# Hot edges sorted by source block and by group of three target blocks, in a fused graph network and expert kernel on one core

### What is the reference?

```python
dst = minimum((3125 * uniform(key, (50000,)) ** 2.0).astype(int32), 99999)

def _L0_gnn_ref(x, W, bias, edge_row, edge_col, edge_val):
    h = x @ W
    msgs = h[edge_col] * edge_val[:, None]
    agg = segment_sum(msgs, edge_row, num_segments=3125)
    return agg + bias

x = x + _L0_gnn_ref(_layernorm(x), L0_gnn_W, L0_gnn_bias, src, dst, edge_weight)
x = x + _L0_ffn_ref(_layernorm(x)[None], ...)[0]          # top 2 of 8 experts
x = x + _L1_gnn_ref(_layernorm(x), stack([src, dst]), edge_weight, ...)   # three layers
x = x + _L1_ffn_ref(_layernorm(x)[None], ...)[0]          # shared and top 2 of 8 experts
```

### What was edited?

Hot edges get 50 buckets in place of 25: the block of `src` times one of two groups of 375 targets, each padded to pairs of tiles. With the 25 cold ones there are 75 buckets, counted and ranked in two sets of 50 and 25. A hot tile's targets are 375 columns wide, all by ScalarE (the first pass writes the tile, the second rewrites it in place); its product covers three blocks, and the products run by pairs in four banks of PSUM from a ring of eight tiles. `A_hot` is laid out as `[P, 3, 2 * N]`. In `stage_prepare` the owners' table is made ahead of the permutation, `A_hot` is zeroed by two DMAs issued by ScalarE in place of two memsets by GpSimd, the permutation and the table cover 560 columns in place of 592, and the bias of the first graph product is no longer added there but block by block beside the dense product.

```diff
-QUAD = 4
-HR = 4 * QUAD
-BY_ACT = 560
-EB = 2 * NT
+GROUP = 3
+GROUPS = HOT // GROUP
+WIDE = GROUP * P
+HR = 16
+RING = 8
+OCTET = 8
+BY_ACT = 8
+EB = (1 + GROUPS) * NT
+SET = 50
+SETS = [(b, min(SET, EB - b)) for b in range(0, EB, SET)]
...
-                g.memset(hot_room[:, lent:], 0.0).then_inc(s_zero, 1)
+                g.memset(pg.slots[:, FILLED:, :], 0.0).then_inc(s_zero, 1)
...
-                pool.wait_ge(s_took, EB)
-                g.memset(hot_room[:, 0:lent], 0.0).then_inc(s_zero, 1)
-                pool.wait_ge(s_zero, 2)
...
-                step(v.tensor_scalar(row_f[:], pay[:, :, 2], float(HOT * P), float(NT), ALU.is_lt, ALU.mult))
-                step(v.tensor_tensor(bucket[:], blk[:], row_f[:], ALU.add))
+                dst_f = pay[:, :, 2]
+                step(v.tensor_scalar(row_f[:], dst_f, float(WIDE), None, ALU.is_lt))
+                for g in range(1, GROUPS):
+                    step(v.scalar_tensor_tensor(row_f[:], dst_f, float((g + 1) * WIDE), row_f[:], ALU.is_lt, ALU.add))
+                step(v.scalar_tensor_tensor(bucket[:], row_f[:], float(NT), blk[:], ALU.mult, ALU.add))
                 for b in range(EB):
                     v.tensor_scalar(oh[:, b, :], bucket[:], float(b), None, ALU.is_equal).then_inc(s_oh, 1)
-
-                dve.wait_ge(s_count, 1)
-                step(v.tensor_copy(counts[:], column_counts))
-                step(v.tensor_tensor_scan(upto[:], counts[:], counts[:], 0.0, ALU.add, ALU.max))
-                v.tensor_scalar(totals[:], pg.ident[0:EB, 0:EB], upto[0:EB, EJ - 1:EJ], None, ALU.mult
-                                ).then_inc(tot_ready, 1)
+                step(v.tensor_scalar(blk[:], row_f[:], -float(WIDE), float(HOT * P), ALU.mult, ALU.add))
+                step(v.scalar_tensor_tensor(blk[:], row_f[:], 0.0, blk[:], ALU.is_gt, ALU.mult))
+                step(v.tensor_tensor(dst_f, dst_f, blk[:], ALU.subtract))
+
+                for s, (first, n) in enumerate(SETS):
+                    dve.wait_ge(s_count, s + 1)
+                    step(v.tensor_copy(counts[:, s, :], column_counts(s)))
+                    step(v.tensor_tensor_scan(upto[:, s, :], counts[:, s, :], counts[:, s, :], 0.0, ALU.add, ALU.max))
+                    v.tensor_scalar(totals[:, s, :], pg.ident[0:SET, 0:SET], upto[0:SET, s, EJ - 1:EJ], None, ALU.mult
+                                    ).then_inc(tot_ready, 1)
                 dve.wait_ge(tot_done, 1)
                 tile_starts(nc, step, buf, EB, split=(NT, ROUND))
...
+                for s, (first, n) in enumerate(SETS):
+                    v.tensor_scalar(later[0:n, s, :], perm.tile_row[0:n, :].rearrange("p (t u) -> p t u", u=PAIR)[:, :, 0],
+                                    starts[0:n, s:s + 1], None, ALU.is_ge).then_inc(s_later, 1)
                 dve.wait_ge(s_oh, EB)
                 for b in range(EB):
...
                 perm.prepare(step, pay, SCATTERED)
-                perm.vector(dve, step, slot_f, place_f, SCATTERED)
-                perm.unpack(step)
-                step(v.tensor_scalar(later[:], perm.tile_row[0:EB, :].rearrange("p (t u) -> p t u", u=PAIR)[:, :, 0],
-                                     starts[0:EB, 0:1], None, ALU.is_ge))
...
-                dve.wait_ge(norm.s_xn, NT)
-                dve.wait_ge(ld_w, 32)
-                v.tensor_tensor(pg.X[:], pg.X[:], bias[:].unsqueeze(1).to_broadcast([P, NT, D]),
-                                ALU.add).then_inc(s_bias, 1)
-                dve.wait_ge(s_bias, 1)
+                perm.vector(dve, step, slot_f, place_f, SCATTERED)
+                perm.unpack(step)
                 dve.wait_ge(s_back, 16)
...
+                pe.wait_ge(s_later, len(SETS))
+                pe.wait_ge(s_took, EB)
+                for s, (first, n) in enumerate(SETS):
+                    last = nc.tensor.matmul(ps_own, pg.ones[0:n, :], later[0:n, s, :], start=(s == 0),
+                                            stop=(s == len(SETS) - 1))
+                last.then_inc(s_own, 1)
...
+                act.wait_ge(s_took, EB)
+                act.dma_start(hot_room[:, rest:].rearrange("p (a c) -> p a c", c=zeros),
+                              zero[0:P, :].unsqueeze(1).to_broadcast([P, room // zeros, zeros])).then_inc(s_wiped, 16)
+                act.dma_start(hot_room[:, 0:rest], zero[0:P, 0:rest]).then_inc(s_wiped, 16)
                 perm.scalar(act)
                 norm.stored(act)
...
                             either_list(i)
 
-        def block_psum(q):
-            b = 4 + q % 2 * 2
-            return pg.ps[0:P, b:b + 2, :].rearrange("p b (d q) -> p (b d) q", q=128)[:, 0:HOT, 0:P]
-
-        def stage_hot(act, first, i):
-
-            act.wait_ge(s_src, i * HR + HR)
-            act.wait_ge(s_dst, i * HR + HR)
-            nc.scalar.copy(key[:, :, 0:2], pg.slots[:, pg.tiles_at(first + i * HR, HR), 0:2]).then_inc(s_key, 1)
-            nc.scalar.activation(key[:, :, 2], pg.slots[:, pg.tiles_at(first + i * HR, HR), 2],
-                                 ACT.Copy, scale=-1.0).then_inc(s_neg, 1)
-
-        def targets(act, i, q):
-
-            act.wait_ge(s_neg, i + 1)
-            for k in range(q * QUAD, (q + 1) * QUAD, PAIR):
+        def block_psum(h):
+            return pg.ps[0:P, 4 + h % 4, :].rearrange("p (d q) -> p d q", q=128)[:, 0:GROUP, 0:P]
+
+        def by_act(k):
+            return k // OCTET * BY_ACT + min(k % OCTET, BY_ACT)
+
+        def key_of(k):
+            return key[:, k // OCTET, k % OCTET, :]
+
+        def stage_hot(act, first, i, c):
+
+            act.wait_ge(s_src, i * HR + OCTET * (c + 1))
+            act.wait_ge(s_dst, i * by_act(HR) + BY_ACT * (c + 1))
+            cols = pg.tiles_at(first + i * HR + c * OCTET, OCTET)
+            at = key[:, c, :, :]
+            nc.scalar.copy(at[:, :, 0:2], pg.slots[:, cols, 0:2]).then_inc(s_key, 1)
+            nc.scalar.activation(at[:, :, 2], pg.slots[:, cols, 2], ACT.Copy, scale=-1.0).then_inc(s_key, 1)
+
+        def targets(act, first, i, h):
+
+            c, mine = h * PAIR // OCTET, [k for k in (PAIR * h, PAIR * h + 1) if k % OCTET < BY_ACT]
+            act.wait_ge(s_key, i * (2 * OCTETS) + 2 * (c + 1))
+            act.wait_ge(s_mm, i * HP + (h + 1))
+            for k in mine:
+                nc.scalar.activation(T[:, k % RING, :], pg.hot_col[:], ACT.Abs,
+                                     bias=key_of(k)[:, 2:3]).then_inc(s_away, 1)
+            for k in mine:
+                act.wait_ge(s_away, i * by_act(HR) + (by_act(k) + 1))
+                nc.scalar.activation(T[:, k % RING, :], T[:, k % RING, :], ACT.Relu, bias=pg.ones[:, 0:1],
+                                     scale=-1.0).then_inc(s_dst, 1)
+            if PAIR * h % OCTET == 0:
+                stage_hot(act, first, i + (c + 1) // OCTETS, (c + 1) % OCTETS)
+
+        def sources(dve, i, h):
+
+            dve.wait_ge(s_key, i * (2 * OCTETS) + 2 * (h * PAIR // OCTET + 1))
+            dve.wait_ge(s_mm, i * HP + (h + 1))
+            for k in (PAIR * h, PAIR * h + 1):
+                if k % OCTET >= BY_ACT:
+                    nc.vector.tensor_scalar(T[:, k % RING, :], pg.hot_col[:], key_of(k)[:, 2:3], 0.0,
+                                            ALU.add, ALU.is_equal)
+                nc.vector.tensor_scalar(S[:, k % RING, :], pg.col[:, 0:P], key_of(k)[:, 0:1], key_of(k)[:, 1:2],
+                                        ALU.is_equal, ALU.mult).then_inc(s_src, 1)
+
+        def hot_product(pe, i, h):
+            pe.wait_ge(s_add, i * HP + (h + 1))
+            pe.wait_ge(s_src, i * HR + (HR + PAIR * (h + 1)))
+            pe.wait_ge(s_dst, i * by_act(HR) + (by_act(HR) + by_act(PAIR * (h + 1))))
+            for d in range(GROUP):
                 for u in range(PAIR):
-                    act.wait_ge(s_dst, i * HR + (k + u + HR - PAIR + 1))
-                    nc.scalar.activation(away[:, u, :], hot_col[:, 0:BY_ACT], ACT.Abs,
-                                         bias=key[:, k + u, 2:3]).then_inc(s_away, 1)
-                if k == q * QUAD:
-                    act.wait_ge(s_mm, i * Q + (q + 1))
-                for u in range(PAIR):
-                    act.wait_ge(s_away, i * HR + (k + u + 1))
-                    nc.scalar.activation(T[:, k + u, 0:BY_ACT], away[:, u, :], ACT.Relu, bias=pg.ones[:, 0:1],
-                                         scale=-1.0).then_inc(s_dst, 1)
-
-        def sources(dve, i, q):
-            if q == 0:
-                dve.wait_ge(s_key, i + 1)
-                dve.wait_ge(s_neg, i + 1)
-            dve.wait_ge(s_mm, i * Q + (q + 1))
-            for k in range(q * QUAD, (q + 1) * QUAD):
-                nc.vector.tensor_scalar(T[:, k, BY_ACT:], hot_col[:, BY_ACT:], key[:, k, 2:3], 0.0,
-                                        ALU.add, ALU.is_equal)
-                nc.vector.tensor_scalar(S[:, k, :], pg.col[:, 0:P], key[:, k, 0:1], key[:, k, 1:2],
-                                        ALU.is_equal, ALU.mult).then_inc(s_src, 1)
-
```

(136 more changed lines are left out.)

145 lines of the change are left out of this document (69 added, 76 removed).

### What did one profiled run look like?

One profiled execution on the slowest core, in us unless ns is written; L12 is line 12 of the kernel. 1 busy time (PEld: TensorE's weight loads), 2 busy tenths in 40 slices (PEclk: granted clock), 3 DMA queues, 4 the chain that ended last, 5 costly groups with the idle time before them and its releaser, 6 DMA issues. The chain is left out here.

```text
span 2884.4 us, 53139 instructions
## 1 busy us (share of the span) xinstructions
PE 2395.0 (83%) x14872; PEld 2162.1 (75%) x14872; DVE 1294.5 (45%) x3702; ACT 982.9 (34%) x2702; POOL 1285.4 (45%) x1342
## 2 busy tenths in 40 slices
PE   5999589999995967677657877577876899999999
PEld 3899589999885754677636776367764799999988
DVE  7799766666534434344343443433434532100121
ACT  5888487878201224000030000310002423333322
POOL 2677665555101444677715777247772011111041
PEclk9999789999985988899878898689997699999999
DMA  3100032222112973433313333133331369999922
GB/s 87 36 4 4 26 90 74 74 78 70 26 39 78 341 249 101 121 105 104 105 24 115 104 104 105 22 114 105 105 105 35 91 226 325 330 326 325 303 81 62
DMA packets 239350, 347.49 MB, mean 120 GB/s; under 512 B 56495, under 2 KB 188544, under 8 KB 238848
## 3 DMA queue, kind: packets, MB, share of 16 engines
q1 hardware_dynamic: 175886, 195.90, 21.2%
q0 software_dynamic: 60096, 146.92, 18.9%
q10 hardware_dynamic: 3250, 3.20, 0.4%
HBM read 306.74 MB, written 38.69 MB: 120 GB/s over the span
## 5 line engine op out<-in xcount | busy, mean ns | idle before, releaser
L815 POOL DMA_INDIRECT z_or_messages<-h_rows,agg_idx x672 | 637.7, 949 | 315.7 <-issue 190.7
L846 PE MATMUL ps<-z_or_messages 128*128 128x125 f32 x2688 | 384.0, 304 | 192.6 <-DMA z_or_messages<-h_rows,agg_idx 95.5
L846 PEld LDWEIGHTS ps<-z_or_messages 128*128 128x128 f32 x2688 | 363.3, 216 | 215.3 <-DVE h_features L873 113.7
L788 ACT CAST agg_idx<-slots 128x4 int32 x232 | 45.6, 196 | 941.8 <-PE ps L846 451.4
L1476 POOL DMA_INDIRECT moe_room<-h_rows,moe_inverse x112 | 105.8, 945 | 556.3 <-PE ps L1566 392.6
L873 DVE TENSOR_TENSOR h_features<-h_features,ps 128x250 f32 x336 | 139.2, 414 | 403.0 <-PE ps L846 334.8
L972 PEld LDWEIGHTS ps<-hot_sources,hot_targets 128*125 128x125 f32 x2688 | 304.0, 190 | 3.4
L972 PE MATMUL ps<-hot_sources,hot_targets 128*125 128x125 f32 x2688 | 303.9, 273 | 0.0
L815 POOL DMA_INDIRECT agg_room<-h_rows,agg_idx x224 | 212.4, 948 | 171.3 <-ACT agg_key L789 107.8
L1735 ACT ACTIVATE moe_room<-ps,moe_b 128x128 f32<-128x128 f32 x560 | 162.7, 367 | 366.1 <-PE ps L1578 366.1
L1578 PE MATMUL ps<-moe_room 128*128 128x128 f32 x2240 | 272.6, 278 | 8.7 <-DVE moe_room L1787 5.0
(11 more groups left out here) (310 smaller groups left out, 3498.8 us busy)
## 6 DMA issues: line engine op xcount, KB each, us to landing
moe_room<-in_L_ffn_W1p_dram SPq DMA_DIRECT2D x56, 1024.0 KB, 7.4
moe_room<-in_L_ffn_W2p_dram SPq DMA_DIRECT2D x56, 1024.0 KB, 7.9
moe_room<-in_L_ffn_w_dram SPq DMA_DIRECT2D x112, 256.0 KB, 4.6
expert_out<-moe_room SPq DMA_DIRECT2D x112, 128.0 KB, 7.0
z_or_messages<-h_rows,agg_idx POOLq DMA_INDIRECT x672, 2.8
h_rows<-moe_xn SPq DMA_DIRECT2D x10, 625.0 KB
h_rows<-layer_rows SPq DMA_DIRECT2D x48, 128.0 KB
agg_room<-h_rows,agg_idx POOLq DMA_INDIRECT x224, 2.8
```

The costliest lines, as they stand in the source:

```text
L815: self.pg.nc.gpsimd.indirect_dma_start(self.G[:, k, :], None, self.pg.H, bass.IndirectOffsetOnAxis(ap=self.idx[:, k:k + 1], axis=0)).then_ ...
L846: last = nc.tensor.matmul(out[:, c, :], self.G[:, k, c * 128:(c + 1) * 128], self.S[:, k, :], start=(u == 0), stop=(u == PAIR - 1))
```

### How fast was the old version?

| | |
|---|---|
| time, median of 3 | 2883.25 us (2882.66 to 2887.0) |
| profiled execution | 2886.4 us, its span 2884.4 us |
| granted TensorE clock, mean | 0.909 |
| busy | PE 2395.0 us (83%), PEld 2162.1, DVE 1294.5, POOL 1285.4, ACT 982.9 |
| first stage (`stage_prepare`) | 0 to about 354 us |
| lists of `stage_aggregate_nodes` | about 358 to 766 us; L972 x2688 busy 303.9 us, L840 x448 busy 109.8 us |
| dense product of that stage, L1093 | x300, busy 67.4 us |
| cold gathers of that stage, L815 | x224, busy 212.4 us on POOL |
| hot targets by ScalarE, L945 and L951 | x224 each, busy 157.3 and 156.9 us |

### What did the forecast say?

In the lists GpSimd's gathers were to set the pace in place of TensorE, at 5.2 us a quarter. The sum was 2883 - 47 (lists) + 23 (sort) = 2859, given as 2861 us, range 2832 to 2888.

### Did it help?

The edit cost 5.0% of the run time.

The changed kernel takes 3028.99 us (median of 4, 3028.57 to 3030.24) against 2883.45 us before (median of 4): a ratio of 1.0503, with a 95% interval of 1.0485 to 1.0521. It is 5% slower, where a gain was forecast. Its profiled execution spans 3026.9 us, with a mean granted clock of 0.882.

A forecast was written before the change was run, and what follows sets the result against it.

The forecast's parts named there:

- a shorter list stage (-47 us): Lists of the first graph product: 392 us before, 345 us after, so 47 us saved.
- a longer sort (+23 us): First stage: ranks of 25 more buckets cost 22 us, one-hots, counts, bases and owners about 11; scatters end about 23 later.
- GpSimd then sets the pace; I take 5.2 us a quarter.: Lists: four gathers on GpSimd take 5.0 us a quarter, TensorE about 4.5, ScalarE 4.3 to 5.0; 5.2 us taken.
- the sum had 345: New lists: 56 quarters at 5.2 us are 291 us, plus 32 for two more hot rounds and 22 for the clock.
- the sum put the old lists at 392 us: Lists before the change: bound by TensorE, about 7.0 us a quarter, 56 quarters making about 392 us.
- 22 us for a lower clock: New lists: a TensorE no longer always busy may be granted a lower clock at times, costing 22 us.
- The zeroing DMA slows the scatters.: First stage: the DMA zeroing `A_hot` slows the scatters; part of the 2900 us case, with no size of its own.
- the sentence on the other side: Passes and hand-over hold a list quarter at 6.0 us (45 us more) while zeroing slows scatters: 2900 us; slower 0.14.
- The shorter permutation is off the path.: First stage: it ends with the last scatter at 336 us, so the shorter permutation and early owners gain nothing.
- The scatters start, and end, about 23 us later.: First stage: with the longer sort ahead of them, the scatters both start and end about 23 us later.

### Why was the prediction wrong?

The forecast was 2861 us, a gain of 0.8% by adding a shorter list stage (-47 us) to a longer sort (+23 us). The kernel took 3029 us. **Its main loss is that VectorE's loop over the lists came to lie in its program where every turn fetches code again**: with 64 one-element memsets put ahead of it, and nothing else changed, the kernel took 2924.7 us, 104 us less. The second is the pair of new zeroing DMAs, which kept ScalarE from its permutation for 119.9 us: with both cut at partition 112 the kernel took 2965.8 us, 63 us less. With both repaired the kernel took 2861.0 us, 1.0% less than the kernel before (ratio 0.9896, 0.9871 to 0.9920). So the step that failed is what the sum left out: it had no term for the place of VectorE's code, and none for ScalarE standing behind its own DMAs.

- **"GpSimd then sets the pace; I take 5.2 us a quarter."** Right only once the code was moved: quarters of 5.1 to 5.3 us, with TensorE waiting for the gather and GpSimd starting one every 1.25 us. As delivered a round took 26.2 us, 6.5 a quarter, since VectorE stopped for about 8 us in each. With the code moved the lists took 344.4 us; the sum had 345. The gain is 63 us and not the 47 forecast because the sum put the old lists at 392 us (56 quarters) where they took 407.1 with their start and end. The 345 held 22 us for a lower clock; the granted clock was 0.95 in the new lists against 0.98 in the old ones, and no run shows what that cost.
- **The loop's place.** No step priced it. From the lists to the dense product the changed kernel fetched 102 packets of instructions against 5, and 5 again with the code moved. At each turn VectorE stood 1.7 to 3.9 us ahead of the loop's branch and 3.3 to 4.7 us behind it, waiting for no other engine. The empty turns, which the loop makes behind the last round because it turns a fixed number of times, pay the same: they kept the dense product waiting 49.1 us against 6.7 before and 8.1 with the code moved. That it is the place and not the new loop was shown in the kernel before: with 86 such memsets it fetched 78 packets more and lost 22 us, with 41 it lost nothing. By the Trainium skill, Runtime: NRT & Kernel Launch, section "Instruction fetch mechanics", such an engine has two pages of 256 instructions in reach, and a branch out of them waits for a fetch. The five placements run (both kernels, the changed one with 64 more, the one before with 41 and with 86 more) fit that rule if an instruction with two waits takes two places and 42 to 79 places stand ahead of what was counted. The page size is the skill's; the constant was fitted, and the count of two places was adopted after the shift by 41 had changed nothing, so only the shift by 86 tested it. (In one round VectorE's trace has 23 rows that do nothing but wait in the changed kernel and 13 before.)
- **Why fetches cost the kernel before nothing in its lists.** With 86 memsets ahead it stood 3.1 to 3.6 us at each turn, not about 8. And there a quarter lasts 6.97 us on TensorE, one-hot sources are made a whole round (16 tiles) ahead, and VectorE had waits of up to 3 us to give. In the changed kernel a quarter needs 5.1 us and the ring holds 8 tiles, two quarters, so a pause of 8 us reaches TensorE. How much of it is the shorter stop and how much the slack is not shown: a longer ring was not tried, nor an 8 us stop in the kernel before.
- **"The zeroing DMA slows the scatters."** It stood only in the sentence on the other side, as a slowing of the scatters. There are two, issued by ScalarE ahead of the permutation, and the issue of the small second one lasted while the large first one moved: 118.6 us at 78 GB/s and a DMA share of 0.34. Cut into 112 and 13 partitions they kept ScalarE for 42.1 us in all, 34.3 of them while the large part moved at 221 GB/s and 0.98. With GpSimd's memsets put back the kernel took 2972.5 us.
- **"The shorter permutation is off the path."** True before, false after: held back by 120 us, the permutation ended 53 us behind the last scatter and set the end of the stage.
- **"The scatters start, and end, about 23 us later."** They started 23.4 us later (107.7 against 84.3). But with both repairs they still ended 47 us later (382.1 against 335.2): 274 us from first to last against 251 before and 259 with GpSimd's memsets put back. So about 15 us go with the zeroing traffic, nearly all in the first 32 of the 192 scatters (57.6 us against 43.4 with memsets). The other 8 us are in every variant of the changed kernel, memsets or DMAs, as 22.0 us for 16 scatters against 21.0 before; their cause is open. About 7 us came back behind them, where the last memset and the bias had stood. So the first stage of the repaired kernel is 39.9 us longer, not 23.
- **The total of the repaired kernel, by spans:** +39.9 (first stage) - 62.6 (lists) + 1.4 (gap) - 1.5 (rest) = -22.8 us, as the spans of 2861.6 and 2884.4 us have it. That the forecast of 2861 us meets this kernel is in part luck, two errors that cancel: the first stage was 17 us worse than forecast, and the old lists were 15 us longer than the sum had them. It is also not the kernel that was forecast.

### What carries over to other kernels?

Price a new transfer by how many DMA engines its slowest dimension gives it: 125 partitions kept ScalarE for 119.9 us where 112 and 13 kept it for 42.1. And look at what the same engine issues next: here it was the small DMA behind the large one that stood. In a kernel with loops, look at the instruction queue of the profile after every change to an engine's program: many packets inside a loop, or pauses with no releaser at its turn, suggest that the place or the length of the code is what changed, and a few dozen instructions put ahead of it can test that. Such pauses may cost nothing until a change takes the slack away: stops of 3.1 to 3.6 us a turn were free in the kernel before, with its ring of 16 tiles and quarters of 6.97 us.

### What did the runs show of the hardware?

- A DMA of 8250 runs of 1120 bytes was issued by ScalarE in 0.96 us, but the next one on the same queue, 125 runs of 1080 bytes, took 118.6 us to issue, while the first was moved. With the first on more DMA engines the second took 34.3 us.
- The same loop on VectorE stopped for about 8 us a turn at one place in the program; 64 instructions later none of its branches cost over 0.3 us. In the kernel before a shift by 86 gave 3.1 to 3.6 us a turn and one by 41 none.
- Empty turns of a loop are not free when its body is out of reach: 22 us in the kernel before with its code moved, 41 us in the changed one.
- A comparison on VectorE of 125x400 elements took 9.2 us, ending 0.3 us behind a GpSimd memset of 7.5 us; with no memset beside it, and one arithmetic step less, it took 0.52 us.
